# Associative layer: the weighted sum over a block of keys in two halves of the queries, the second half behind the first score unit of the next pair

## The chip, the cores and the metric

The kernel runs on one core of one Trainium2 chip. The metric is device microseconds of one execution. The kernel before takes 2912.74 us (median of 3 runs, 2912.13 to 2915.54).

## The reference, cut to what matters

The program computes four residual layers on an input of 8 batches of 512 tokens of width 128: an associative (Hopfield-like) attention, causal attention with a mixture of experts, a state space layer with a feed-forward part, and the causal layer with its experts again. The change touches the first layer alone. What that layer computes, with 16 heads of 8 features and two steps:

```
q, k, v = projections of the normalised x, each (batch, 512, 16 heads, 8)
q, k = unit vectors of q, k
state = q
for _ in range(2):
    sim = einsum('bqhd,bkhd->bqhk', state, k)
    att = softmax(sim, axis=-1)
    state = einsum('bqhk,bkhd->bqhd', att, v)
o = state.reshape(B, S, H) @ Wo + bo
```

The weighted sum is the last line of the loop. Softmax's division is done behind it: v carries columns of ones, so that the sum of the weights comes out beside the weighted sum.

## The kernel before

Function `hopfield` does the two steps. Work is cut into quads: four heads of one batch. A quad has 512 queries and four blocks of 128 keys (NT = 4). The program runs over slots (c, g), c from 0 to 9 and g from 0 to 3, 40 in all, which the texts number 4c + g. Slot (c, g) does the first step of batch c (kind FIRST, c below 8) and the second step of batch c - 2 (kind SECOND, c of 2 or more). So slots 0 to 7 and 32 to 39 have one kind, and slots 8 to 31 both. `chunks` writes c = 0 to 2 and 7 to 9 out and runs c = 3 to 6 as a hardware loop of four turns.

A pair is one block of keys of one kind: four pairs in a slot of one kind, eight in a slot of both. A pair has two units (p2 = 0, 1), each of two heads. PE computes a unit's scores (keys on partitions, 512 queries, two matmuls on the two halves of the rows, line 645) into one of two score buffers. ACT takes the exponential of a unit (128 x 1024, line 606) into one of four buffers `pr`, two for each parity of the pair. Then PE computes the pair's product, the weighted sum (line 658): four matmuls, one for each head, with 32 columns of v and ones as weights and 512 queries in f32, which accumulate over the four blocks of keys in `h_o`. Each of the four shows as two matmuls and two weight loads in the trace.

The second step has scores that need the largest value of each query subtracted. It is found ahead: for each quad of the second step, two slots earlier, PE computes 16 score tiles (the maxima, `h_m`, line 622) into two buffers, DVE reduces each (line 699), PE turns the 16 results (the turn, line 629) at the head of the next slot, DVE copies them (line 708), and SP stores them as a row of the queries. So slots 6 to 37 have 16 maxima each: two a pair where there are eight pairs, four a pair where there are four. Slots 0 to 5 and 38, 39 have none.

Order on PE is written out by hand in `slot` (lines 663 to 679): in pair p the first score unit of pair p + 1, a maximum, the second score unit of pair p + 1, a maximum, the product of pair p, further maxima. Each engine runs its own order, and semaphores count: `scored` (units of scores), `exped` (exponentials), `weighed` (products). A score unit waits for the exponential that last read its score buffer (line 642). A product waits for both exponentials of its pair (line 656). An exponential waits for its scores and for the product that last read its `pr` buffer, that of two pairs before (line 605). GpSimd copies v for a quad when `weighed` tells that an earlier quad is done (line 587), DVE takes a finished quad when `weighed` reaches its count (line 711), and SP loads queries and keys by `scored` (lines 538 to 560).

Of the kernel before, what the change touches and what calls it, by code (L numbers as in the profile page):

```python
# [23 lines left out]
B, S, D = 8, 512, 128  # L24
NT = S // P
TILES = B * NT
NH, HD = 16, 8
QUADS = NH // 4
# [370 lines left out]
def hopfield(nc, name, v, q_stack, k_stack, wt, spread, state_parts, parts):  # L399
# [3 lines left out]
    ONES = 32  # L403
    SECOND, FIRST = 1, 0
    LAST = NQ + LAG
    with Scope(nc, name) as sc:
        qs = [[sc.sb(f"qs{k}{i}", [P, 2, S], BF16) for i in range(RING)] for k in range(2)]
        ks = [[sc.sb(f"ks{k}{i}", [P, 2, S], BF16) for i in range(RING)] for k in range(2)]
        vq = [sc.sb(f"vq{i}", [P, NT, 4, ONES]) for i in range(4)]
        pr = [sc.sb(f"pr{i}", [P, 2, S]) for i in range(4)]  # L410
# [11 lines left out]
        set_up, cleared, scored, exped, weighed, valued = (sc.sem(n) for n in "set_up cleared scored exped weighed valued".split())  # L422
# [8 lines left out]
        def fixed(c):  # L431
            return isinstance(c, int)

        def kinds(c):

            return [k for k in (SECOND, FIRST) if not fixed(c) or (c >= 2 if k == SECOND else c < B)]

        def pairs(c):

            return [(k, kb) for kb in range(NT) for k in kinds(c)]  # L440

        def following(c, g, n=1):
            return (c + 1, g + n - QUADS) if g + n >= QUADS else (c, g + n)

        def units(c, g):

            if not fixed(c):
                return 64 * c + (16 * g - 64)
            t = QUADS * c + g
            return 8 * t + 8 * (min(max(t, LAG), NQ) - LAG)  # L450
# [7 lines left out]
        def order(c, g, k):  # L458

            if not fixed(c):  # L460
                return 8 * c + (2 * g - 8 + (1 if k == FIRST else 0))
            t = QUADS * c + g
            return t + min(max(t, LAG), NQ) - LAG + (1 if k == FIRST and SECOND in kinds(c) else 0)

        def parity(g, c, k):

            both = len(kinds(c)) == 2
            return (2 * g + (1 if k == FIRST else 0)) % 4 if both else g % 4

        def o_of(g, c, k):  # L470
            return o_ps[k] if len(kinds(c)) == 2 else o_ps[(g + 1) % 2]

        def has_tops(c, g, back=0):

            return not fixed(c) or LAG <= QUADS * c + g + LEAD - back < LAG + NQ

        def tops(c, g):

            return (c - 2, g + LEAD) if g + LEAD < QUADS else (c - 1, g + LEAD - QUADS)

        def use(q, n):
            return (TURN + 1) * (QUADS * q[0] + q[1]) + n

        def chunks(eng, body):

            for c in range(3):
                for g in range(QUADS):
                    body(c, g)
            with eng.Fori(0, 4) as turns:
                for g in range(QUADS):  # L490
                    body(turns + 3, g)
            for c in range(7, B + 2):
                for g in range(QUADS):
                    body(c, g)

        with nc.Block() as block:
# [114 lines left out]
            @block.tensor  # L611
            def _(pe):

                def maximum(c, g, n):

                    q, (j, qt) = tops(c, g), TOPS[n]
                    if n == 0:
                        pe.wait_ge(ld[SECOND][q[1]], LOADS[SECOND] * 16 * (q[0] + 1))
                    if not (fixed(c) and use(q, n) < 2):
                        pe.wait_ge(m_read, use(q, n) - 1)  # L620
                    at = slice(TILE * (j % 2), TILE * (j % 2 + 1))
                    pe.matmul(m_ps[(g + n) % 2][:, :], qs[SECOND][q[1]][at, j // 2, qt * P:(qt + 1) * P],  # L622
                              ks[SECOND][q[1]][at, j // 2, :], start=True, stop=True).then_inc(m_done, 1)

                def turn(c, g):

                    q = tops(c, g - 1) if g else (c - 2, 1)
                    pe.wait_ge(m_read, use(q, TURN))
                    pe.transpose(m_ps[(g + 1) % 2][0:4 * NT, 0:P],
                                 top[(g + 1) % 2][:, :, :, :].rearrange("p a j t -> p (a j t)"), ident).then_inc(m_done, 1)  # L630

                def scores(c, g, p, p2):

                    k, kb = pairs(c)[p]
                    b = c if k == FIRST else c - 2
                    if kb == 0:
                        pe.wait_ge(ld[k][g], LOADS[k] * 16 * (b + 1))
                        if k == SECOND:
                            pe.wait_ge(sh[g % 2], 64 * b + 32 * (g // 2 + 1))
                    before = units(c, g) + 2 * p + p2 - 1  # L640
                    if not (fixed(c) and before <= 0):
                        pe.wait_ge(exped, before)
                    for par in range(2):
                        at = slice(TILE * par, TILE * (par + 1))
                        mm = pe.matmul(s_ps[p2][:, par, :], ks[k][g][at, p2, kb * P:(kb + 1) * P],  # L645
                                       qs[k][g][at, p2, :], start=True, stop=True)
                    mm.then_inc(scored, 1)

                def product(c, g, p):

                    k, kb = pairs(c)[p]
                    if kb == 0:
                        if not (fixed(c) and order(c, g, k) < 2):
                            pe.wait_ge(NM.sem, NM.at(order(c, g, k) - 2, "tok"))
                        pe.wait_ge(valued, order(c, g, k) + 1)
                    pe.wait_ge(exped, units(c, g) + 2 * p + 2)
                    for j in range(4):
                        mm = pe.matmul(o_of(g, c, k)[32 * j:32 * j + ONES, :], vq[parity(g, c, k)][:, kb, j, :],  # L658
                                       pr[2 * (p % 2) + j // 2][:, j % 2, :],
                                       start=(kb == 0), stop=(kb == NT - 1), skip_group_check=True)  # L660
                    mm.then_inc(weighed, 1)

                def slot(c, g):
                    n = len(pairs(c))
                    each = TURN // n
                    taken = range(each) if has_tops(c, g) else ()
                    for p in range(n):
                        for p2 in range(2):
                            if p + 1 < n:
                                scores(c, g, p + 1, p2)  # L670
                            elif not (fixed(c) and QUADS * c + g + 1 == LAST):
                                scores(*following(c, g), 0, p2)
                            if p == 0 and p2 == 0 and has_tops(c, g, 1):
                                turn(c, g)
                            for m in taken[p2:p2 + 1]:
                                maximum(c, g, each * p + m)
                        product(c, g, p)
                        for m in taken[2:]:
                            maximum(c, g, each * p + m)

                zeros = feat[:, :]
                pe.wait_ge(cleared, 1)
                for _ in range(5):
                    pe.matmul(s_ps[0][:, 0, :], zeros[:, 0:P], zeros, start=True, stop=True)
                for p2 in range(2):
                    scores(0, 0, 0, p2)
                chunks(nc.tensor, slot)

            @block.vector
            def _(dve):  # L690
# [1766 lines left out]
def program(nc, x_dram, pack_a, pack_f, pack_s, out):  # L2457
# [4 lines left out]
    with Scope(nc, "all") as sc:  # L2462
# [10 lines left out]
        with Scope(nc, "heads") as st:  # L2473
            wt_a = st.sb("wt_a", [P, PACK_A.width])
            parts = Parts(st, "h")
            hopfield_prepare(nc, x, h, v, wt_a, stacks[0], stacks[1], pack_a, x_dram, wt, pack_f, parts)

            spread = st.sb("spread", [P, B, S])
            hopfield(nc, "h", v, stacks[0], stacks[1], wt_a, spread, state_parts, parts)
            causal("layer2", spread, Parts(st, "layer2"), (spread, wt_a))  # L2480
# [92 lines left out]
```

## Time and profile before

The profiled execution took 2913.81 us; its span from the first to the last instruction is 2912.1 us. The median of the runs shown is 2912.74 us.

| | whole span |
|---|---|
| PE | 2005.7 us busy, 69%, 10732 matmuls |
| DVE | 2075.6 us, 71% |
| ACT | 1270.2 us, 44% |
| POOL | 802.6 us, 28% |
| exponentials of the layer, line 606 | 512, 498.0 us busy, 1022 ns each, 97.5 us idle before them |
| products of the layer, line 658 | 2048 matmuls, 274.5 us busy, 608 ns each |
| scores of the layer, line 645 | 1024 matmuls, 223.1 us busy |
| maxima of the layer, line 622 | 512 matmuls, 190.9 us busy |
| reductions of the layer, line 699 | 512, 333.3 us busy, 680 ns each |

Busy time is the time in which at least one of an engine's instructions runs; matmuls overlap, so the sum of their durations is larger. Idle time before a group is put down to what ended it. The layer's products run from 163 to 741 us of the span.

### The profile page before, as it was taken

To read this page: it belongs to the slowest core of one execution; us is meant where nothing else is said; L and a number is where in the kernel's file an instruction comes from. 1 tells how busy PE (TensorE), PEld (TensorE's weight loads), DVE (VectorE), ACT (ScalarE), POOL (GpSimd) and SP (SyncE) were. 2 spreads that over 40 slices of the span, in tenths; PEclk is the share of its full clock that TensorE was granted. 3 is DMA by queue.
4 is the path that set the end of the run, shared out by engine and by line. 5 is a ranking of instruction groups with operands and counts; after the bars stand their busy time and mean duration, and the time that the engine had idled before them with its cause. 6 is when DMAs were issued, how large, how long until landed. Compare 5 with 4: busy or idle time off the path is not lost. (4 is left out here: it accounts for less than half of the span.)

```text
span 2912.1 us, 44043 instructions
## 1 busy us (share of the span) xinstructions
PE 2005.7 (69%) x10732; PEld 680.4 (23%) x10732; DVE 2075.6 (71%) x4301; ACT 1270.2 (44%) x1555; POOL 802.6 (28%) x992
## 2 busy tenths in 40 slices
PE   4479999998657888762226767676676578887622
PEld 2211222211222222242111111111123222222421
DVE  6647777788577878667258889898945777876671
ACT  5778999985432545400023333333223334554000
POOL 2200000000131323210225666666611313333102
PEclk8799999999777999855657677777688779998555
DMA  4332111210141111120300000000001411110203
GB/s 150 92 91 59 55 56 56 59 38 27 54 118 49 46 46 42 34 87 0 106 0 0 1 0 0 0 0 0 0 1 41 127 44 46 46 46 30 87 0 105
DMA packets 131987, 133.56 MB, mean 46 GB/s; under 512 B 18240, under 2 KB 120768, under 8 KB 131648
## 3 DMA queue, kind: packets, MB, share of 16 engines
q1 hardware_dynamic: 130624, 129.95, 15.4%
q0 software_dynamic: 1280, 2.62, 0.3%
q8 instruction: 38, 0.62, 0.1%
q14 instruction: 45, 0.37, 0.0%
HBM read 68.80 MB, written 57.02 MB: 43 GB/s over the span
## 5 line engine op out<-in xcount | busy, mean ns | idle before, releaser
L606 ACT ACTIVATE h_pr<-h_s 128x1024 f32<-128x1024 f32 x512 | 498.0, 1022 | 97.5 <-PE h_s L645 86.1
L945 ACT ACTIVATE layer_attn_pr<-layer_attn_s 128x1024 f32<-128x1024 f32 (+2 forms) x384 | 327.6, 881 | 341.3 <-PE layer_attn_s L995 340.9
L699 DVE TENSOR_REDUCE h_top<-h_m 128x1 f32<-128x512 f32 x512 | 333.3, 680 | 105.0 <-PE h_m L622 104.1
L2333 POOL TENSOR_TENSOR all_v<-ss_st,ss_c_sb 128x512 f32<-128x512 f32 x256 | 345.2, 1351 | 213.9 <-DVE ss_st L2270 212.5
L930 POOL TENSOR_SCALAR_AFFINE_SELECT layer_attn_pr<-layer_attn_pr 128x256 f32<-128x256 f32 (+1 forms) x384 | 185.5, 483 | 502.6 <-ACT layer_attn_pr L945 502.4
L1075 DVE CUSTOM_DVE_ANT_0 layer_attn_masked_m<-layer_attn_m,layer_attn_ramp 128x384 bf16<-128x384 f32 (+1 forms) x512 | 303.4, 614 | 20.1 <-PE layer_attn_m L967 13.0
L967 PE MATMUL layer_attn_m<-layer_attn_ks,layer_attn_qs 64*128 64x128 bf16 (+3 forms) x1024 | 283.2, 321 | 49.3 <-DVE layer_attn_top L1075 37.0
L2270 DVE TENSOR_TENSOR_SCAN ss_st<-ss_decay,ss_u 128x512 f32<-128x512 f32 x256 | 309.5, 1209 | 0.0
L658 PE MATMUL h_o<-h_pr,h_vq 128*32 128x512 f32 x2048 | 274.5, 608 | 0.5 <-ACT h_pr L606 0.5
L2038 PE MATMUL ss_u<-ss_stack,ss_spread 96*128 96x512 bf16 x256 | 117.4, 471 | 177.9 <-DVE ss_st L2270 177.8
L645 PE MATMUL h_s<-h_qs,h_ks 64*128 64x512 bf16 x1024 | 223.1, 386 | 6.9 <-ACT h_pr L606 5.6
L1071 DVE TENSOR_REDUCE layer_attn_top<-layer_attn_m 128x2 f32<-128x256 f32 (+1 forms) x256 | 142.9, 559 | 103.5 <-PE layer_attn_m L971 98.2
L2262 DVE TENSOR_TENSOR ss_u<-ss_fb,ss_u 128x512 f32<-128x512 f32 x256 | 174.0, 683 | 58.4 <-PE ss_u L2038 57.0
L1009 PE MATMUL layer_attn_o<-layer_attn_pr,layer_attn_vq 128*32 128x512 f32 (+3 forms) x2048 | 202.7, 469 | 4.3 <-POOL layer_attn_pr L930 4.0
L622 PE MATMUL h_m<-h_ks,h_qs 64*128 64x512 bf16 x512 | 190.9, 383 | 18.0 <-DVE h_top L699 17.5
L995 PE MATMUL layer_attn_s<-layer_attn_qs,layer_attn_ks 64*128 64x512 bf16 (+3 forms) x1024 | 178.9, 315 | 10.6 <-ACT layer_attn_pr L945 10.4
L587 POOL COPY h_vq<-all_v 128x128 f32<-128x128 f32 (+1 forms) x64 | 18.6, 293 | 526.4 <-PE h_o L658 526.4
L967 PEld LDWEIGHTS layer_attn_m<-layer_attn_ks,layer_attn_qs 64*128 64x128 bf16 x1024 | 85.9, 95 | 300.9 <-DVE layer_attn_top L1075 167.4
L645 PEld LDWEIGHTS h_s<-h_qs,h_ks 64*128 64x128 bf16 x1024 | 52.9, 93 | 257.9 <-ACT h_pr L606 224.2
L2048 PE MATMUL ss_y_ps<-all_v,space_wt_s 128*32 128x512 f32 x512 | 103.5, 894 | 5.7 <-POOL all_v L2333 4.7
L2169 ACT ACTIVATE ss_stack<-ss_m_ps 96x512 bf16<-96x512 f32 x64 | 37.8, 590 | 142.5 <-PE ss_m_ps L2029 142.5
L2038 PEld LDWEIGHTS ss_u<-ss_stack,ss_spread 96*128 96x128 bf16 x256 | 25.7, 102 | 312.7 <-DVE ss_st L2270 261.8
(347 smaller groups left out, 3061.5 us busy)
## 6 DMA issues: line engine op xcount, KB each, us to landing
layer_attn_qs<-stack_q SPq DMA_DIRECT2D x128, 98.0 KB
h_ks<-stack_k SPq DMA_DIRECT2D x128, 96.0 KB
stack_q<-heads_layer_q_part SPq DMA_DIRECT2D x96, 128.0 KB, 2.3
stack_k<-heads_layer_k_part SPq DMA_DIRECT2D x96, 128.0 KB, 2.3
layer_attn_ks<-stack_k SPq DMA_DIRECT2D x128, 96.0 KB
expert_planes<-layer_experts_in_zeros SPq DMA_DIRECT2D x16, 512.0 KB, 2.9
h_qs<-stack_q SPq DMA_DIRECT2D x64, 98.0 KB
stack_q<-heads_h_q_part SPq DMA_DIRECT2D x48, 128.0 KB, 2.3
```

What stands on the lines that cost most here:

```text
L606: act.activation(pr[2 * (p % 2) + p2][:, :, :], s_ps[p2][:, :, :], ACT.Exp, scale=1.0)\
L622: pe.matmul(m_ps[(g + n) % 2][:, :], qs[SECOND][q[1]][at, j // 2, qt * P:(qt + 1) * P], ks[SECOND][q[1]][at, j // 2, :], start=True, stop= ...
L645: mm = pe.matmul(s_ps[p2][:, par, :], ks[k][g][at, p2, kb * P:(kb + 1) * P], qs[k][g][at, p2, :], start=True, stop=True)
L658: mm = pe.matmul(o_of(g, c, k)[32 * j:32 * j + ONES, :], vq[parity(g, c, k)][:, kb, j, :], pr[2 * (p % 2) + j // 2][:, j % 2, :], start=(k ...
L699: dve.tensor_reduce(top[g % 2][:, j % 2, j // 2, qt:qt + 1], m_ps[(g + n) % 2][:, :], AX.X, ALU.max, negate=True).then_inc(m_read, 1)
L930: pool.affine_select(out=diag, in_=diag, compare_op=ALU.is_ge, fill=0.0, base=0, pattern=pattern, channel_multiplier=-1).then_inc(masked, 1)
L945: act.activation(pr_of(g, u)[:, :, 0:w], s_ps[u % 2][:, :, 0:w], ACT.Exp, scale=SCALE)\
L967: mm = pe.matmul(m[:, to:to + keys], qs[r][at, j // 2, qt * P:(qt + 1) * P], ks[r][at, j // 2, 0:keys], start=(k == 0), stop=not pair, ski ...
L1009: mm = pe.matmul(o_ps[g % 2][32 * j:32 * j + ONES, lo:S], vq[g % 2][:, kb, j, :], p, start=(kb == 0), stop=(kb == NT - 1), skip_group_chec ...
L1075: dve.tensor_tensor_reduce(out=masked_m[n % 2][:, 0:keys], in0=m[:, 0:keys], in1=ramp[:, S - keys:S], scale=-1.0, scalar=3e38, op0=ALU.add ...
L2270: dve.tensor_tensor_scan(out=st[j % STATES][:, :], data0=decay[f][:, :], data1=u_ps[BANK[j]][:, :], initial=0.0, op0=ALU.mult, op1=ALU.add ...
L2333: pool.tensor_tensor(hc[j % HC], st[j % STATES][:, :], c_sb[f][:, :], ALU.mult)\
```

## The change

`product` gets a fourth argument, `half`, and multiplies 256 of the 512 queries. The accumulator's start flag is given by the first half of the first block alone, and `weighed` is told by the second half alone. `slot` issues the first half where the whole product stood, and the second half of the pair before behind the first score unit of the following pair (at the head of a slot, that of the slot before, ahead of the turn). One second half closes the layer.

```
-                def product(c, g, p):
+                def product(c, g, p, half):
                     k, kb = pairs(c)[p]
-                    if kb == 0:
+                    lo, hi = half * (S // 2), (half + 1) * (S // 2)
+                    if kb == 0 and half == 0:
...
                     pe.wait_ge(exped, units(c, g) + 2 * p + 2)
                     for j in range(4):
-                        mm = pe.matmul(o_of(g, c, k)[32 * j:32 * j + ONES, :], vq[parity(g, c, k)][:, kb, j, :],
-                                       pr[2 * (p % 2) + j // 2][:, j % 2, :],
-                                       start=(kb == 0), stop=(kb == NT - 1), skip_group_check=True)
-                    mm.then_inc(weighed, 1)
+                        mm = pe.matmul(o_of(g, c, k)[32 * j:32 * j + ONES, lo:hi], vq[parity(g, c, k)][:, kb, j, :],
+                                       pr[2 * (p % 2) + j // 2][:, j % 2, lo:hi],
+                                       start=(kb == 0 and half == 0), stop=(kb == NT - 1), skip_group_check=True)
+                    if half:
+                        mm.then_inc(weighed, 1)
...
                                 scores(*following(c, g), 0, p2)
+                            if p2 == 0 and p:
+                                product(c, g, p - 1, 1)
+                            elif p2 == 0 and not (fixed(c) and c == g == 0):
+                                old = (c, g - 1) if g else (c - 1, QUADS - 1)
+                                product(*old, len(pairs(old[0])) - 1, 1)
                             if p == 0 and p2 == 0 and has_tops(c, g, 1):
                                 turn(c, g)
...
-                        product(c, g, p)
+                        product(c, g, p, 0)
...
                 chunks(nc.tensor, slot)
+                product(B + 1, QUADS - 1, NT - 1, 1)
```

## Rows read from the trace of the kernel before

**Rows 1.** Busy us of each engine in one stretch, granted clock, DMA share, GB/s.
```profile
236.00:645.00 409.00, 397.85 (x2720) 87.46 (x2716) 317.56 (x590) 373.86 (x386) 14.07 (x48) 1.00 0.19 53
```

**Rows 2.** Timeline of ACT, merged: start, us, engine, line, count, idle before.
```profile
161.04 49.24 ACT L606 ACTIVATE h_pr<-h_s 128x1024 f32<-128x1024 f32 x52 [16.58 <-PE h_s L645]
...
236.52 8.94 ACT L606 ACTIVATE h_pr<-h_s 128x1024 f32<-128x1024 f32 x9 [0.52 <-PE h_s L645]
...
303.84 9.09 ACT L606 ACTIVATE h_pr<-h_s 128x1024 f32<-128x1024 f32 x9 [0.69 <-PE h_s L645]
...
518.64 1.02 ACT L606 ACTIVATE h_pr<-h_s 128x1024 f32<-128x1024 f32 x1 [0.51 <-PE h_s L645]
520.41 5.97 ACT L606 ACTIVATE h_pr<-h_s 128x1024 f32<-128x1024 f32 x6 [0.75 <-PE h_s L645]
...
577.12 8.94 ACT L606 ACTIVATE h_pr<-h_s 128x1024 f32<-128x1024 f32 x9 [0.52 <-PE h_s L645]
...
644.67 1.02 ACT L606 ACTIVATE h_pr<-h_s 128x1024 f32<-128x1024 f32 x1 [0.95 <-PE h_s L645]
...
728.58 11.35 ACT L606 ACTIVATE h_pr<-h_s 128x1024 f32<-128x1024 f32 x12 [0.29 <-PE h_s L645]
```

**Rows 3.** Timelines of one pair in the middle, PE, weight loads and ACT.
```profile
499.81 0.39 PE L645 MATMUL h_s<-h_qs,h_ks 64*128 64x512 bf16 x2
500.03 0.38 PE L622 MATMUL h_m<-h_ks,h_qs 64*128 64x512 bf16 x1
500.25 0.39 PE L645 MATMUL h_s<-h_qs,h_ks 64*128 64x512 bf16 x2
500.32 1.02 ACT L606 ACTIVATE h_pr<-h_s 128x1024 f32<-128x1024 f32 x1
500.77 0.16 PEld L658 LDWEIGHTS h_o<-h_pr,h_vq 128*32 128x32 f32 x8 [0.36 <-issue]
500.78 1.07 PE L658 MATMUL h_o<-h_pr,h_vq 128*32 128x512 f32 x8
501.24 1.02 ACT L606 ACTIVATE h_pr<-h_s 128x1024 f32<-128x1024 f32 x1
501.77 0.39 PE L645 MATMUL h_s<-h_qs,h_ks 64*128 64x512 bf16 x2
502.31 0.39 PE L645 MATMUL h_s<-h_qs,h_ks 64*128 64x512 bf16 x2
```

**Rows 4.** Timeline of PE in the causal layer: a product of 256 queries.
```profile
1035.28 0.64 PE L1009 MATMUL layer_attn_o<-layer_attn_pr,layer_attn_vq 128*32 128x256 f32 x8
1035.85 0.39 PE L967 MATMUL layer_attn_m<-layer_attn_ks,layer_attn_qs 64*128 64x512 bf16 x1
```

**Rows 5.** Timeline of PE in a slot without maxima.
```profile
191.43 0.39 PE L645 MATMUL h_s<-h_qs,h_ks 64*128 64x512 bf16 x2 [0.29 <-ACT h_pr L606]
...
191.75 1.07 PE L658 MATMUL h_o<-h_pr,h_vq 128*32 128x512 f32 x8
```

**Rows 6.** Timeline of PE and DVE at the end of a slot.
```profile
504.07 0.38 PE L622 MATMUL h_m<-h_ks,h_qs 64*128 64x512 bf16 x1
...
504.49 0.69 DVE L699 TENSOR_REDUCE h_top<-h_m 128x1 f32<-128x512 f32 x1 [0.78 <-PE h_m L622]
...
504.81 1.06 PE L658 MATMUL h_o<-h_pr,h_vq 128*32 128x512 f32 x8
...
506.43 0.28 PE L629 MATMUL h_m<-heads_wt_a,h_top 128*16 128x128 f32 x1 [0.23 <-DVE h_top L699]
...
507.53 1.07 PE L658 MATMUL h_o<-h_pr,h_vq 128*32 128x512 f32 x8
```

**Rows 7.** Timeline of DVE in slot 34, four maxima a pair.
```profile
679.43 2.48 DVE L699 TENSOR_REDUCE h_top<-h_m 128x1 f32<-128x512 f32 x4 [0.30 <-PE h_m L622]
...
682.51 2.48 DVE L699 TENSOR_REDUCE h_top<-h_m 128x1 f32<-128x512 f32 x4 [0.60 <-PE h_m L622]
...
685.60 1.29 DVE L699 TENSOR_REDUCE h_top<-h_m 128x1 f32<-128x512 f32 x2 [0.60 <-PE h_m L622]
```

## The prediction

> **What bounds the kernel now.** I started from the page: the change touches one layer, the associative one (tiles named h_), so its stretch is what counts. A table by stretch [rows 1] puts its middle, 236 to 645 us, at a granted clock of 1.00 with PE busy 398 of 409 us and ACT 374. Both look full, so busy time doesn't tell which one sets the pace. The timeline of ACT does [rows 2]: 52 exponentials without a break take 49.24 us in the opening slots, which have no maxima, 1.89 us a pair of units; the middle, slots 8 to 31, runs from 236.52 to 303.84 (four slots before the rolled loop), to 577.12 (its 16 slots) and to 644.67 (four after it). That is 67.32, 4 x 68.32 and 67.55 us for four slots of eight pairs, 2.1 us a pair. So in the middle ACT waits a little in each pair.
>
> For what? One pair in detail [rows 3]. The first score unit starts at 499.81, its exponential at 500.32, the next exponential at 501.24 (0.92 behind, the closest spacing), which lasts 1.02; at 502.31 the second score unit that waited for it starts. From there to the product is 0.53 (500.25 to 500.78), and from the product to the next first score unit 1.00 (500.78 to 501.77). Round that loop: 502.31 - 499.81 + 0.53 + 1.00 = 4.03 us for two pairs, 2.02 a pair. PE alone needs nearly as much: score 0.22, maximum 0.22, score and maximum 0.53, product 0.99 = 1.96 (499.81 to 501.77). Two limits lie 0.06 apart, and the change loosens the one and tightens the other.
>
> **The change, part by part.** Each product (four heads, 512 queries) becomes two of 256 queries; the second goes behind the first score unit of the next pair. The product's four matmuls, which show as eight in the trace, become sixteen there. No DMA is added, and no wait is added that isn't met already: a second half waits for the same exponentials as the first. What moves is the count `weighed`, told now by the second half.
>
> *The cost on PE.* The trace of before has the same product with 256 queries, in the causal layer [rows 4]: it starts at 1035.28 and the next matmul at 1035.85, so 0.57, where 512 queries take 1.00. A product straight behind a score unit starts 0.32 after it [rows 5]; the maximum that follows there now starts 0.22 after it. A pair is then: score to second half 0.32, second half 0.57, maximum 0.22, score and maximum 0.53, first half 0.57 = 2.21 us against 1.96. Bounds: each of the two new edges 0.03 dearer, 2.27; or PE hides them and only the loop below holds, 2.15. I take 2.21, the sum of the rows.
>
> *The loop.* The old loop gets 0.43 shorter, 1.80 a pair. But a new one closes within one pair. An exponential overwrites the buffer that the product two pairs back reads, so it waits for the second half of that product, which stands behind the first score unit, which waits for the previous exponential: exponential 1.02, to the score unit 0.05 (502.26 to 502.31), to the second half 0.32, its busy time 0.64 [rows 4], and to the start of the exponential 0.12 (500.20, the end of the score unit, to 500.32) = 2.15. So even with PE's edges free the pair would take over 2.02.
>
> PE at 2.21 decides where there are maxima, the loop at 2.15 where there are none.
>
> A rule of the Trainium skill against these rows: in "TensorE: Matmul & The Clock Gate", section "Back-to-back issue gap", a matmul of 256 columns in a stream costs 262 cycles and one of 512 costs 518, so halving would add a few nanoseconds a pass. By that PE would stay near 1.96, the loop of 2.15 would set the middle too, and the sum below would come to about +24 us, not +34. Rows 4 disagree: two halves cost 1.14, not 1.00, so the rows decide.
>
> *The end of a slot.* There PE waits for DVE [rows 6]. Before, product to product is 507.53 - 504.81 = 2.72. DVE takes the last but one maximum 0.42 after its matmul starts (504.07 to 504.49), the turn comes 1.94 after that and the next product 1.10 after the turn, and the change touches none of these. From that matmul to the pair's first half is 0.75 on PE (500.03 to 500.78, [rows 3]), so first half to first half is 0.42 + 1.94 - 0.75 + 1.10 = 2.71: the second half fills the wait. A slot is 7 x 2.21 + 2.71 = 18.18 us. The head of each batch adds stalls behind DVE's extra work, now 0.51 + 0.75 = 1.26 [rows 2]; the two pairs that they span get 0.19 slacker each, so 0.9. Four slots: 72.7 + 0.9 = 73.6.
> Middle: 4 x (73.6 - 68.32) + (73.6 - 67.32) + (73.6 - 67.55) = 21.1 + 6.3 + 6.0 = +33.4 us.
>
> *Slots without maxima.* Slots 0 to 5 are 24 pairs that go from 1.89 to 2.15: +6.2. Slots 38 and 39 run at the same pace (12 exponentials in 11.35, [rows 2]); some 7 pairs there: +1.8.
>
> *Slots with four maxima a pair* (6, 7, and 32 to 37) are bound by DVE, and here the change helps. DVE waits for PE three times a slot, 0.30 + 0.60 + 0.60 us [rows 7], always because the next maximum stands behind a whole product. The product shrinks by 0.43, so at most 1.29 comes back. But the second half now stands between a score unit and the next maximum: walking one slot with the same gaps (a maximum 0.57 after a first half; where a second half stands ahead of it, 0.31 + 0.57 after the maximum before; DVE 0.43 behind a maximum's start and 0.62 a reduction), the waits left are 0.02, 0.19, 0.11, 0.03 and 0.05, so 1.50 - 0.40 = 1.1 us a slot. Slot 32 has stalls of its own (it is the one before 665 us), so seven slots: -7.7. Bounds 0 and -9.
>
> The last product, with nothing between its halves, costs 0.1. Everything behind the layer starts when it ends and moves along whole; SP's and POOL's waits on `scored` and `weighed` come up to a microsecond later, under copies and loads that are made a slot or more ahead.
>
> **Sum.** 33.4 + 6.2 + 1.8 - 7.7 + 0.1 = +33.8 us. The profiled execution took 2913.81 us (span 2912.1), 1.1 above the median of the runs shown; 2913.8 + 33.8 - 1.1 = 2946 us, 1.2% slower.
>
> **Rivals.**
> (a) *The old loop was the only limit.* The edges between product and scores are no occupancy but latency that PE hides when more is queued, and the exponential's wait is met early. Then a pair falls to PE's 1.96 in the middle: 24 slots x 8 x 0.06 = -11.5, 0.2 less at each of 24 ends of slots = -5, DVE's slots -8: about 2888 us. For it: ACT could go at 0.92 a unit, and PE's weight-load row is idle most of the time. Against it: the 0.57 of rows 4 was read between full queues, and the loop of 2.15 doesn't depend on it. It needs both a pair under 2.02 on PE and a second half that ends over 0.13 earlier.
> (b) *PE's queue can't feed it.* A pair has 14 matmuls and 14 weight loads in 2.0 us now, 22 and 22 in 2.21 then, 50 ns an instruction, denser than the middle (5436 instructions in 409 us, 75 ns, [rows 1]). If 55 ns is the least, a pair takes 2.42, 192 pairs give +40 more, 2986 us. Against it: the eight weight loads of a product lie within 0.16 us [rows 3].
> (c) *The gain in DVE's slots pays for the rest.* If the pair rises only to 2.05 (halves that overlap in part) the middle costs about 8 and the slots bound by DVE give 8 back: 2913 us. It needs the loop to be 0.1 shorter than its rows.
>
> **Numbers.** Forecast 0.78, (a) 0.09, (b) 0.07, (c) 0.06. The forecast's own range: 2.15 a pair instead of 2.21 takes 10 off, 2.27 adds 10, the stalls at the heads of batches 5 either way, no gain in DVE's slots adds 8. Reaching a little toward (c) and (b): 2922 to 2964. A measurement of this kernel tells about 0.2% from no change, 6 us. Slower 0.86 (forecast, (b), a little of (c)), same 0.05, faster 0.09.
>
> **What would show it.** In the middle, starts of first score units 2.2 us apart with ACT idle about 0.2 before each second exponential, and that idle time ended by PE's product line, which ends none of ACT's now; the product's second half 0.32 behind the score unit and 0.57 to the maximum; the opening 52 exponentials no longer one piece; DVE's waits in 665 to 728 us down from 0.60. The forecast is wrong if pairs stay at 2.0 or less, or if the second half starts within 0.25 of the score unit.

## The result

The changed kernel takes 2950.88 us (median of 4 runs, 2947.09 to 2959.79) against 2913.59 for the kernel before beside it: ratio 1.0132, 95% interval 1.0106 to 1.0158. That is 37 us slower, with 31 to 46 inside the interval. The forecast was 2946 us, 33 over its base, and the range 2922 to 2964 holds the time.

Both profiled executions can be laid side by side: 2913.81 and 2947.09 us, +33.3. First, how ACT waits in the changed kernel (view: who waited for whom, 300 to 660 us; columns: total us, times, longest).

```profile
ACT h_pr L606 <- PE h_o L659: 55.0, 157, 1.1
...
ACT h_pr L606 <- PE h_s L645: 1.3, 5, 0.3
```

Before, each wait of an exponential shown in [rows 2] was ended by PE's score line. Now 157 of 162 are ended by the product. The timeline of one pair in the middle answers to [rows 3]:

```profile
512.25 0.39 PE L645 MATMUL h_s<-h_qs,h_ks 64*128 64x512 bf16 x2
512.57 0.64 PE L659 MATMUL h_o<-h_pr,h_vq 128*32 128x256 f32 x8
513.14 0.39 PE L622 MATMUL h_m<-h_ks,h_qs 64*128 64x512 bf16 x1
513.14 0.60 PE L645 MATMUL h_s<-h_qs,h_ks 64*128 64x512 bf16 x2
513.27 1.94 ACT L606 ACTIVATE h_pr<-h_s 128x1024 f32<-128x1024 f32 x2 [0.27 <-PE h_o L659]
513.58 0.38 PE L622 MATMUL h_m<-h_ks,h_qs 64*128 64x512 bf16 x1
513.89 0.64 PE L659 MATMUL h_o<-h_pr,h_vq 128*32 128x256 f32 x8
514.46 0.39 PE L645 MATMUL h_s<-h_qs,h_ks 64*128 64x512 bf16 x2
```

Read it down: score unit 0.32 to the second half, 0.57 to the maximum, 0.44 for the maximum and the second score unit (one of whose two matmuls uses the same half of the rows as the maximum), 0.31 to the first half, 0.57 to the next score unit: 2.21 us from 512.25 to 514.46, where the kernel before took 1.96 to 2.07. PE doesn't stand still once in it, while ACT stands 0.27.

In the slots without maxima (timeline of ACT, two pairs, and PE beside them) the pair is 2.16 long and PE does stand still:

```profile
175.67 1.94 ACT L606 ACTIVATE h_pr<-h_s 128x1024 f32<-128x1024 f32 x2 [0.22 <-PE h_o L659]
177.83 1.94 ACT L606 ACTIVATE h_pr<-h_s 128x1024 f32<-128x1024 f32 x2 [0.22 <-PE h_o L659]
```
```profile
176.75 0.39 PE L645 MATMUL h_s<-h_qs,h_ks 64*128 64x512 bf16 x2 [0.29 <-ACT h_pr L606]
177.06 0.64 PE L659 MATMUL h_o<-h_pr,h_vq 128*32 128x256 f32 x8
177.66 0.39 PE L645 MATMUL h_s<-h_qs,h_ks 64*128 64x512 bf16 x2
```

Here the ring of waits shows: PE waits 0.29 for an exponential (176.75), the second half follows at 177.06 and ends at 177.70, and ACT, which waited 0.22 for it, starts at 177.83.

Where the time went, from the first exponential of one slot to that of a later one. The starts of slots 0, 8, 34 and 38 in the kernel before (slots 6 and 32 start inside merged lines, at 206.34 and 639.68):

```profile
161.04 49.24 ACT L606 ACTIVATE h_pr<-h_s 128x1024 f32<-128x1024 f32 x52 [16.58 <-PE h_s L645]
...
230.14 1.97 ACT L606 ACTIVATE h_pr<-h_s 128x1024 f32<-128x1024 f32 x2 [1.11 <-PE h_s L645]
...
669.93 1.97 ACT L606 ACTIVATE h_pr<-h_s 128x1024 f32<-128x1024 f32 x2 [1.10 <-PE h_s L645]
...
722.63 1.97 ACT L606 ACTIVATE h_pr<-h_s 128x1024 f32<-128x1024 f32 x2 [1.10 <-PE h_s L645]
```

And in the changed kernel (timeline of ACT, slots 0, 6, 8, 32, 34, 38):

```profile
162.93 3.77 ACT L606 ACTIVATE h_pr<-h_s 128x1024 f32<-128x1024 f32 x4 [17.24 <-PE h_s L645]
...
215.07 1.94 ACT L606 ACTIVATE h_pr<-h_s 128x1024 f32<-128x1024 f32 x2 [0.32 <-PE h_o L659]
...
238.62 1.94 ACT L606 ACTIVATE h_pr<-h_s 128x1024 f32<-128x1024 f32 x2 [0.94 <-PE h_o L659]
...
680.78 1.94 ACT L606 ACTIVATE h_pr<-h_s 128x1024 f32<-128x1024 f32 x2 [0.32 <-PE h_o L659]
...
709.89 1.94 ACT L606 ACTIVATE h_pr<-h_s 128x1024 f32<-128x1024 f32 x2 [0.94 <-PE h_o L659]
...
759.37 1.94 ACT L606 ACTIVATE h_pr<-h_s 128x1024 f32<-128x1024 f32 x2 [0.94 <-PE h_o L659]
```

| slots | before, us | after, us | difference | forecast |
|---|---|---|---|---|
| 0 to 5, no maxima | 45.3 | 52.2 | +6.9 | +6.2 |
| 6, 7, four maxima a pair | 23.8 | 23.6 | -0.2 | -2.2 |
| 8 to 31, both kinds | 409.5 | 442.2 | +32.6 | +33.4 |
| 32, 33, four maxima | 30.2 | 29.1 | -1.1 | -1.1 |
| 34 to 37, four maxima | 52.7 | 49.5 | -3.2 | -4.4 |
| 38, 39 and what ends the layer | 20.6 | 21.2 | +0.6 | +1.9 |
| the layer | 582.2 | 617.6 | +35.5 | +33.8 |

The rest isn't touched by the change and differs between executions: the layer started 1.9 us later and the stages behind it took 4.1 us less, so the spans differ by 33.3. The -1.1 of slots 32 and 33 can't be put down to the change either: PE's granted clock was at its lower level, 0.50, for 10.3 us of them before (653.5 to 663.8) and for 6.9 us after (693.6 to 700.5).

### The profile page after: what moved, and what is told of

The parts are those of the page before. It is cut to its first block and busy times, and to the rows that moved or that the text cites. A ratio compares the mean times of both kernels' runs of the same rounds, so it can differ in the third digit from the quotient of the medians.

```text
span 2945.3 us, 48143 instructions
## 1 busy us (share of the span) xinstructions
PE 2050.7 (70%) x12780; PEld 723.6 (25%) x12780; DVE 2077.5 (71%) x4301; ACT 1269.1 (43%) x1555; POOL 802.7 (27%) x992
## 5 line engine op out<-in xcount | busy, mean ns | idle before, releaser
L659 PE MATMUL h_o<-h_pr,h_vq 128*32 128x256 f32 x4096 | 328.1, 392 | 0.8 <-ACT h_pr L606 0.8
L645 PE MATMUL h_s<-h_qs,h_ks 64*128 64x512 bf16 x1024 | 251.6, 385 | 10.2 <-ACT h_pr L606 10.2
L622 PE MATMUL h_m<-h_ks,h_qs 64*128 64x512 bf16 x512 | 196.8, 385 | 10.5 <-DVE h_top L707 8.5
L659 PEld LDWEIGHTS h_o<-h_pr,h_vq 128*32 128x32 f32 x4096 | 80.9, 108 | 158.4 <-issue 143.1
```

The costliest lines, as they stand in the source:

```text
L659: mm = pe.matmul(o_of(g, c, k)[32 * j:32 * j + ONES, lo:hi], vq[parity(g, c, k)][:, kb, j, :], pr[2 * (p % 2) + j // 2][:, j % 2, lo:hi], ...
```

## The experiments

Two things had been put forward as the price: PE's time for going once more from scores to a product and back (middle slots), and the exponential's wait for the second half (slots without maxima). The gain was said to lie where DVE is the limit. Slots 0 to 5, 8 to 31 and 34 to 37 are the gauges. All times of slots are from ACT's timeline of the profiled execution.

| run | slots 0 to 5 | 8 to 31 | 34 to 37 | total, median us | ratio to before |
|---|---|---|---|---|---|
| before | 45.3 | 409.5 | 52.7 | 2912.9 to 2913.6 | |
| the change | 52.2 | 442.2 | 49.5 | 2950.9 | 1.0132 |
| halves, eight buffers | 43.8 | 441.9 | 51.2 | 2945.2 | 1.0115 |
| halves together | 45.4 | 410.1 | 52.8 | 2914.1 | 1.0008 |
| whole, moved | 62.0 | 492.0 | 54.4 | 3020.5 | 1.0374 |
| whole, moved, eight buffers | 45.3 | 406.1 | 54.4 | 2916.2 | 1.0005 |
| each slot its own | 43.8 | 407.3 | 49.5 | 2908.7 | 0.9986 |
| halves in slots of four maxima | 45.3 | 408.4 | 49.5 | 2906.6 | 0.9983 |
| whole, moved, maxima side by side, eight buffers | 45.3 | 399.1 | 57.9 | 2911.7 | 0.9996 |
| best of each | 43.8 | 398.2 | 49.0 | 2899.3 | 0.9946 |
| before, eight buffers | 45.3 | 409.5 | 52.7 | 2914.6 | 1.0002 |

**The wait taken away.** The changed kernel with four more buffers, so that an exponential waits for the product four pairs back.

```
+        pr += [zt[:, 2 * i:2 * i + 2, :] for i in range(4)]
...
-   act.wait_ge(weighed, ... + p - 1)
+   act.wait_ge(weighed, ... + p - 3)
-   act.activation(pr[2 * (p % 2) + p2][:, :, :], ...
+   act.activation(pr[2 * (p % 4) + p2][:, :, :], ...
```

> The changed kernel with eight buffers for the exponentials instead of four (the other four lie in a tile that this layer doesn't use), so that an exponential waits for the product four pairs back, not two. Theory: in slots 8 to 31 PE's extra edges (2.21 us a pair) set the pace, so those stay at about 442 us in all; in slots 0 to 5 the wait for the second half does (2.16), so they fall from 52.2 to about 45 or a little less. Total about 8 us under the changed kernel, 2943. Rival 1, the wait for the second half sets the pace everywhere: slots 8 to 31 fall to about 395 (PE 1.96 a pair), total about 2895. Rival 2, PE's edges alone: slots 0 to 5 stay at 52, total unchanged.

The middle stayed: 441.9 against 442.2. Its PE timeline is the changed kernel's to the hundredth:

```profile
400.78 0.39 PE L646 MATMUL h_s<-h_qs,h_ks 64*128 64x512 bf16 x2
401.10 0.64 PE L660 MATMUL h_o<-h_pr,h_vq 128*32 128x256 f32 x8
401.67 0.39 PE L623 MATMUL h_m<-h_ks,h_qs 64*128 64x512 bf16 x1
401.68 0.60 PE L646 MATMUL h_s<-h_qs,h_ks 64*128 64x512 bf16 x2
402.11 0.38 PE L623 MATMUL h_m<-h_ks,h_qs 64*128 64x512 bf16 x1
402.42 0.64 PE L660 MATMUL h_o<-h_pr,h_vq 128*32 128x256 f32 x8
402.99 0.39 PE L646 MATMUL h_s<-h_qs,h_ks 64*128 64x512 bf16 x2
```

2.21 us from 400.78 to 402.99, with no exponential waiting for a product in the middle: PE's own time. Slots 0 to 5 fell by 8.4 us, from 52.2 to 43.8, so there it was the wait; ACT's timeline shows four exponentials in 3.62 us, and the next four, without a gap:

```profile
168.79 3.86 ACT L607 ACTIVATE h_pr<-h_s 128x1024 f32<-128x1024 f32 x4
172.41 3.90 ACT L607 ACTIVATE all_zt<-h_s 128x1024 f32<-128x1024 f32 x4
176.03 3.96 ACT L607 ACTIVATE h_pr<-h_s 128x1024 f32<-128x1024 f32 x4
```

Neither rival stands. (Slots 34 to 37 are 1.7 longer here: PE's granted clock was at its lower level, 0.50, from 685 to 709 us in this execution, and slot 34, which starts at 705.17, took 14.07 us; the three behind it took 12.34 to 12.45, as in the changed kernel.)

**The buffers alone.** The same edit in the kernel before.

> The kernel before with eight buffers for the exponentials, nothing else. Theory: none of its exponentials waits for a product, so nothing changes: slots 0 to 5 45.3 us, slots 8 to 31 409 to 410, total 2913. Rival: the buffers themselves, not the shorter wait, gave slots 0 to 5 of the changed kernel their 8.4 us back, and slots 0 to 5 fall here too.

Nothing moved in any slot, and the total is the same (1.0002, interval 0.9987 to 1.0017). So before the change no exponential was held by a product, and the 8.4 us of the last run are those of the wait.

**Halving without moving.**

```
                         product(c, g, p, 0)
+                        product(c, g, p, 1)
...
-                            if p2 == 0 and p:
-                                product(c, g, p - 1, 1)
```

> Both halves stand where the whole product stood, one behind the other; nothing moves. Theory: the cost on PE is in going from scores to a product and back, not in halving, so the two together take about 1.05 us instead of 1.00, the old loop gets 0.05 us longer for two pairs, slots 8 to 31 take 412 to 418 us (409.5 before), slots 0 to 5 about 46 (45.3 before), total 2917 to 2924. Rival: each half costs 0.57 us wherever it stands, 1.14 together: PE needs 2.10 a pair, slots 8 to 31 about 436, total about 2942.

Halving costs nothing that can be measured: 410.1 in the middle (409.5 before), 1.0008 (0.9995 to 1.0020) in all. PE's timeline, where sixteen matmuls of 256 queries now stand together:

```profile
461.59 0.39 PE L645 MATMUL h_s<-h_qs,h_ks 64*128 64x512 bf16 x2
461.82 0.38 PE L622 MATMUL h_m<-h_ks,h_qs 64*128 64x512 bf16 x1
462.13 1.07 PE L659 MATMUL h_o<-h_pr,h_vq 128*32 128x256 f32 x16
463.13 0.39 PE L645 MATMUL h_s<-h_qs,h_ks 64*128 64x512 bf16 x2
```

1.00 from the product to the next score unit, as for the whole product [rows 3]. I had expected 1.05 us and 3 to 8 us more in the middle; neither came. The 0.14 that two halves cost apart (2 x 0.57 - 1.00) and the longer lead of 0.10 (0.32 from the score unit to the second half, where the maximum followed after 0.22) are the price of the place, not of the number of instructions. Scores and product differ in the rows they use, in the columns of their weights and in the type; which of these makes the price, no run separates. This run also answers the rival of a PE queue that can't feed it: 22 matmuls and 22 weight loads a pair, and no loss.

**Moving without halving**, first with the four buffers of before.

```
-                        product(c, g, p)
...
+                            if p2 == 0 and p:
+                                product(c, g, p - 1)
```

> The whole product, not halved, behind the first score unit of the next pair; four buffers as before. Theory: no edge is added, but the loop through the exponential's wait is exponential 1.02, to the score unit 0.05, to the product 0.32, its busy time 1.07, to the exponential 0.12 = 2.58 us a pair: slots 0 to 5 take about 62 us (45.3 before), slots 8 to 31 about 500 (409.5 before), total 3010 to 3035. Rival, that wait costs nothing and only PE's edges count: PE needs 1.98 a pair, slots 0 to 5 stay at 45, total 2900 to 2913.

Slots 0 to 5 took 62.0 us, as forecast, and the total 3020.5 lies in its range; the middle took 492.0, 8 less than expected. The loop of 2.58 stands in the timeline of ACT and PE:

```profile
192.03 1.94 ACT L606 ACTIVATE h_pr<-h_s 128x1024 f32<-128x1024 f32 x2 [0.74 <-PE h_o L658]
193.11 0.39 PE L645 MATMUL h_s<-h_qs,h_ks 64*128 64x512 bf16 x2 [0.89 <-ACT h_pr L606]
193.43 1.07 PE L658 MATMUL h_o<-h_pr,h_vq 128*32 128x512 f32 x8
194.63 1.94 ACT L606 ACTIVATE h_pr<-h_s 128x1024 f32<-128x1024 f32 x2 [0.66 <-PE h_o L658]
```

From 192.03: 1.08 to the score unit, 0.32 to the product, 1.20 to the next exponential, 2.60 in all, with both engines waiting in turn.

**Moving without halving, with eight buffers.** Neither price is left, and the old loop is cut.

> The whole product behind the first score unit of the next pair, with eight buffers for the exponentials. Theory: both costs of the change are gone and the old loop is cut as the change cut it, so PE's 1.97 us a pair is left where there are maxima and ACT's 0.92 a unit where there are none: slots 8 to 31 take 396 to 403 us (409.5 before), slots 0 to 5 about 44 to 45 (45.3), total 2898 to 2908, under the kernel before. Rival, the old loop was not what held the kernel before: slots 8 to 31 at 409, total 2913.

The middle fell to 406.1, by 3.4 us, not to 396 to 403; slots 0 to 5 stayed at 45.3 and the slots of four maxima grew (54.4 against 52.7 in 34 to 37), so the total shows no difference (1.0005, 0.9993 to 1.0017). By slots, 3.2 of the 3.4 us are in the rolled loop: its twelve slots that don't head a batch fell by 0.2 to 0.3 us each (from 16.66 to 17.11 down to 16.43 to 16.85), its four others by 0.1 at most. Slot 8 fell by 0.4, and the slots written out behind the heads, 16.43 to 16.51 before, stayed at 16.41 to 16.51. My expectation left out the extra work at the heads of batches, about 1.3 us each in six slots, and took the loop of waits of [rows 3] for all of the middle. Cutting it shortened those twelve rolled slots only.

**One part alone: halves only where DVE is the limit.**

```
+                def halved(c, g):
+                    return fixed(c) and (6 <= QUADS * c + g < 38 and len(kinds(c)) == 1)
...
-                        product(c, g, p)
+                        product(c, g, p, 0 if halved(c, g) else None)
```

> One part of the change alone: halves only in the slots with four maxima a pair (6, 7, 32 to 37), the whole product at its old place elsewhere, four buffers. Theory: DVE is the limit there and waits for PE behind a whole product, so slots 34 to 37 take about 49.5 us (52.7 before), 6 and 7 about 23.5 (23.8), the others as before, total about 2908. Rival: the gain came from what stands around those slots, and 34 to 37 stay at 52.7.

As expected: 34 to 37 in 49.5 us, 6 and 7 in 23.5, total 2906.6, ratio 0.9983 (0.9967 to 0.9998). The layer took 575.9 us against 582.2. Of these 6.3 us, 3.2 lie in 34 to 37. What I hadn't expected is 1.1 in slot 8 (19.65 to 18.56) and 1.1 from slot 38 to the end (20.6 to 19.5): both follow a halved slot, and their own products are whole. Slots 32 and 33, with the lower clock as long as before (10.2 us), took 29.8 for 30.2. This part of the change is worth keeping by itself; what the change lost lies in the other slots.

**The parts put together by slots.** Eight buffers, halves in the slots of one kind, the whole product moved in those of both.

> With eight buffers: halves, placed as in the changed kernel, in the slots of one kind (0 to 7 and 32 to 39), and the whole product behind the first score unit in the slots of both kinds (8 to 31). If the costs and gains found so far belong to their slots and add up: slots 0 to 5 about 43.8 us and 38 to the end about 19.5 (as the changed kernel with eight buffers), slots 34 to 37 about 49.5 (as the changed kernel), slots 8 to 31 about 406 (as the whole product moved with eight buffers), the layer about 572 us against 582 before, total about 2902, 0.3 to 0.4% under the kernel before. Rival: the gains of the slots are paid back where the kinds of slot meet, total 2913.

Slots 0 to 5, 34 to 37 and 38 on came out as expected (43.8, 49.5, 19.5), the middle 1 us over. The total, 2908.7 (0.9986, 0.9976 to 0.9996), is lower than before but not by the 10 us expected. In the profiled execution, at 2922.4 the longest of the twelve, slots 6 and 7 took 36.0 us. A table of PE's clock (columns as [rows 1]) says why:

```profile
206.00:222.00 16.00, 14.29 (x93) 3.17 (x92) 7.55 (x14) 8.49 (x9) 0.29 (x1) 0.68 0.30 82
222.00:242.00 20.00, 20.00 (x99) 3.85 (x97) 12.39 (x21) 8.18 (x8) 0.29 (x1) 0.50 0.23 61
```

The granted clock fell to 1.2 GHz there, from 211.8 to 246.0 us, where it was 1.00 in the changed kernel. In the 16 us up to 206, while slots 0 to 5 went at ACT's pace, PE had matmuls running for 15.9 us, against 13.8 in the changed kernel and 14.5 before. Three runs have this order in slots 0 to 5, and their profiled executions differ: here the clock fell for 34 us, in the last run below for 7 us (211.0 to 217.9), in the changed kernel with eight buffers not at all; in the eight others it didn't fall there. That points to the order, which keeps PE busier there, but three executions don't show it. The fall accounts for this execution, not for the median, whose 6.7 us over the expectation stay open.

**PE's own time, tested from the other side.** If PE is the limit of the middle, taking 0.2 us of PE's work out of a pair must show. The two maxima of a pair are put together behind the second score unit, on different halves of the rows.

```
-        TOPS = [(j, qt) for j in range(4) for qt in range(NT)]
+        TOPS = [(2 * a + par, qt) for a in range(2) for qt in range(NT) for par in range(2)]
...
-                            for m in taken[p2:p2 + 1]:
+                            for m in taken[0:2] if p2 else ():
```

> As the whole product moved with eight buffers, but the two maxima of a pair stand together behind the second score unit and on different halves of the rows, as the two matmuls of a score unit do. Theory: PE's own time sets the middle, so a pair gets 0.2 us of PE back (1.97 to about 1.76) and ACT's pace of 1.85 to 1.9 a pair is left: slots 8 to 31 fall from 406 to 385 to 395 us. Rival: DVE or a loop of waits sets the middle and slots 8 to 31 stay at 406 or rise.

The middle fell by 7.0 us to 399.1, short of the 395 that I gave as the worst of the theory, but not at the rival's 406. A pair on PE:

```profile
475.72 0.39 PE L646 MATMUL h_s<-h_qs,h_ks 64*128 64x512 bf16 x2
475.94 0.38 PE L623 MATMUL h_m<-h_ks,h_qs 64*128 64x512 bf16 x2
476.16 0.38 PE L646 MATMUL h_s<-h_qs,h_ks 64*128 64x512 bf16 x2
476.47 1.07 PE L659 MATMUL h_o<-all_zt,h_vq 128*32 128x512 f32 x8
477.47 0.39 PE L646 MATMUL h_s<-h_qs,h_ks 64*128 64x512 bf16 x2
```

Two maxima pass in the time of one, and the pair takes 1.75 us of PE (475.72 to 477.47). ACT is then the limit inside a slot, at 0.94 a unit. What is left is at the end of a slot, where ACT stands 0.86 us behind the turn. In the slots of four maxima the same arrangement is bad, 57.9 us in 34 to 37 instead of 54.4.

**The best of each by slots**: the last order in slots 8 to 31, halves with a maximum behind each score unit in the others, eight buffers.

> With eight buffers: in the slots of both kinds (8 to 31) the whole product behind the first score unit and the two maxima side by side, in the slots of one kind halves placed as in the changed kernel, with a maximum behind each score unit. If the gains found by slots add up: slots 8 to 31 about 399 us (as with maxima side by side), slots 0 to 5 about 43.8, slots 34 to 37 about 49.5, 38 to the end 19.5, the layer 565 to 570 us against 582 before, total 2894 to 2902, 0.4 to 0.6% under the kernel before. Rival: the order of the maxima that alternates between the halves of the rows costs the slots of one kind what it gives the others, total 2908 to 2913.

2899.3 us, ratio 0.9946 (0.9929 to 0.9964): 0.5% under the kernel before, within what was expected. Middle 398.2, slots 34 to 37 in 49.0, the layer 565.3 against 582.2. The order of the maxima that alternates between the halves of the rows, which all slots have here, cost the slots of four maxima nothing (49.0 for 49.5 in the run by slots), so what harmed them in the run before this one was not the alternation by itself.

## Why the prediction was right, and where its steps were not

- *PE's time for a pair with maxima*, 2.21 from rows of the causal layer and of the slots without maxima: measured 2.21, and it stays with the wait gone. A slot that doesn't head a batch was 18.18 by the sum and 18.05 to 18.51 in the profile; the four slots of a turn of the rolled loop 73.6 by the sum, 73.61 measured (373.26 to 446.87 in ACT's timeline).
- *The loop through the second half*, 2.15: measured 2.16 inside a slot (2.19 with a slot's start, 8.75 us for four pairs), and gone with eight buffers. The double of it, the whole product moved, came out at 62.0 us for 62 expected.
- *The wait at the end of a slot* that the second half fills: 18.06 less 7 x 2.21 leaves 2.59 for 2.71. With the heads of batches, the middle came to +32.6 for 33.4. The prediction's marks, 236.52 and 644.67, stand four exponentials behind the starts of slots 8 and 32 (230.14 and 639.68); between its own marks the change cost 34.2 us.
- *The slots of four maxima* were mis-sized: -7.7 for seven slots, measured -4.6 over all eight, with the -1.1 of slots 32 and 33 that the clock blurs; that this is the forecast's own number for them is luck. The walk had left 0.40 us of DVE's waits in a slot. DVE's timeline (answering to [rows 7]) shows more:

```profile
707.25 2.61 DVE L707 TENSOR_REDUCE h_top<-h_m 128x1 f32<-128x512 f32 x4 [0.39 <-PE h_m L622]
710.12 2.61 DVE L707 TENSOR_REDUCE h_top<-h_m 128x1 f32<-128x512 f32 x4 [0.26 <-PE h_m L622]
```

 0.39 and 0.26, and 2.61 where four reductions took 2.48, so 0.13 is hidden inside each. PE's timeline has the cause:

```profile
708.14 0.84 PE L622 MATMUL h_m<-h_ks,h_qs 64*128 64x512 bf16 x2
708.70 0.50 PE L645 MATMUL h_s<-h_qs,h_ks 64*128 64x512 bf16 x2
709.13 0.64 PE L659 MATMUL h_o<-h_pr,h_vq 128*32 128x256 f32 x8
```

 The second of the two maxima behind a first half (it starts at 708.59) waits for DVE, and behind it in PE's order wait the score unit and the second half. The second half starts 0.54 after that maximum, where the walk had 0.31: it had let the score unit pass. A slot came to 12.34 instead of 13.03, a gain of 0.69, not 1.1 (slot 36 gained 1.16). Slot 6 took 0.44 longer.
- *Slots 38, 39* and the end: +1.9 forecast, +0.6 measured. The run with halves in the slots of four maxima alone shows what was left out: behind a halved slot 37 this stretch is 1.1 us shorter, though its own products are whole. Why is not shown.
- *What bounded the middle before* was only half right. The loop of waits, 2.02 a pair, was read in a rolled slot and holds there; in the slots written out cutting the loop gave nothing, and what shortened them was less work for PE (15.84 to 16.09 with the maxima side by side). It did not enter the sum, which went from measured slots.
- The prediction's estimate from the Trainium skill ("TensorE: Matmul & The Clock Gate", section "Back-to-back issue gap"), that halving costs a few nanoseconds, was set aside with the 0.57 of [rows 4]. For halving it agrees with the run: two halves together took 1.00 us. What rows 4 hold besides is the step from a product back to other matmuls, and the change pays that step twice because it parts the halves. The sum was right since it used the row as a whole; the reason given with it, that halving itself costs 0.14, was wrong.
- Rivals: (a), that PE hides the steps, would need 1.96; it fell with the 2.21 that eight buffers left. (b), that PE's instructions can't be fed, fell with the halves together. (c), that the pair rises only to 2.05, fell with the same 2.21.
- By sums, +33.8 was forecast and the layer grew by 35.5, but the terms missed by +0.7, +2.0, -0.8, 0.0, +1.2 and -1.3 in the order of the table. That they come to less than 2 us together is partly luck, and that the spans differ by 33.3 is more so: the stages behind the layer took 4.1 us less by themselves.
- The median of the timed runs is 3.8 us over the profiled execution; the runs from 2947 to 2960 go with mean granted clocks of 0.812 to 0.804. What of that the change brings about is not settled.

## What to carry to other kernels

Before moving a piece of work to break a loop of waits, add up the engine's own time round the same pair, with the price of every change of neighbours from rows of the same engine: here the loop was 0.06 us a pair above that time and the move cost 0.25. Ask also who counts on the moved piece; the semaphore told by the second half closed a shorter and dearer loop through the buffers. When a change helps one kind of stretch (here, of slot) and harms another, a table by slots shows it, and the change can be made where it helps.

## What the runs showed of the hardware that I had not expected

Sixteen matmuls of 256 columns, as the trace counts them, take the same 1.00 us back to back as eight of 512, while going once more from 64-row scores to a 128-row product and back made a pair 0.25 us longer (2.21 against 1.96, with the granted clock at 1.00). And two maxima on different halves of the rows pass in 0.22 us, the time of one, though they are written to different tiles: that was worth 7 us in slots 8 to 31, where a maximum had stood alone.
